# Sums of squares and root ahead of output projection and gelu, rotary product ahead of norm steps

**Profiler page.** How to read it: one execution, slowest core, us unless ns; L and a number is a source line. 1 busy time by engine, 2 the same in 40 slices (tenths; PEclk the granted TensorE clock), 3 DMA queues, 4 the chain that set the end, 5 groups by cost and what they waited for, 6 DMA issues and landing times.

```text
span 4025.5 us, 166527 instructions
## 1 busy us (share of the span) xinstructions
PE 3718.3 (92%) x68864; PEld 2418.3 (60%) x68864; DVE 2873.8 (71%) x4194; ACT 2837.4 (70%) x4629; POOL 2597.6 (65%) x1946
## 2 busy tenths in 40 slices
PE   6989968999999999999999999999999999999997
PEld 2444426666666666666666666666666666666664
DVE  5666536777777777777777777777777777777774
ACT  3666656777777777677777777777677777777774
POOL 3212127776787777777776867667777777777672
PEclk6999978999999999999999999999999999999998
DMA  0000016555555555555555555555555555555553
GB/s 30 2 3 3 3 49 179 159 163 154 165 160 160 162 150 161 160 156 164 156 160 152 172 156 159 155 148 168 152 168 157 155 159 165 160 160 161 149 155 97
DMA packets 371435, 548.41 MB, mean 136 GB/s; under 512 B 57696, under 2 KB 268256, under 8 KB 370272
## 3 DMA queue, kind: packets, MB, share of 16 engines
q1 hardware_dynamic: 370272, 537.37, 46.7%
q10 hardware_dynamic: 384, 0.00, 0.0%
HBM read 21.50 MB, written 4.19 MB: 6 GB/s over the span
## 4 chain that ended last, share of the span: by engine, by line
PE 45%; DVE 14%; issue 7%; DMA 6%; ACT 5%; SPq 5%; POOL 3%; DVEq 0%; POOLq 0%; ACTq 0%
PE s_psum L1396 7%; PE ov_psum L1426 5%; DVE qk_t L1588 4%; PE ow_psum L1449 4%; PE qk_psum L1488 3%; SPq L998 3%; PE t_psum L1437 3%; PE ov_psum L1375 3%; PE qk_psum L1499 3%; DMA swapped<-xn 3%; DMA v_sh<-v_in 3%; DVE z L1573 2%; PE qk_psum L1340 2%; PE qk_psum L1342 2%; PE qk_psum L1341 2%
## 5 line engine op out<-in xcount | busy, mean ns | idle before, releaser
L1117 POOL TENSOR_TENSOR swapped<-swapped,rope 128x512 f32<-128x512 f32 x768 | 1124.8, 1485 | 872.1 <-DMA swapped<-xn 861.5
L1588 DVE SCALAR_TENSOR_TENSOR qk_t<-norms,z 128x1024 f32<-128x1024 f32 x384 | 615.3, 1602 | 12.8 <-DMA norms<-rnx 9.0
L1213 ACT ACTIVATE v_in<-t_psum 128x512 f32<-128x512 f32 x384 | 228.2, 594 | 508.2 <-PE t_psum L1364 508.1
L1123 POOL TENSOR_TENSOR z<-z,swapped 128x512 f32<-128x512 f32 x384 | 581.7, 1515 | 0.0
L1595 DVE TENSOR_REDUCE mx<-s_psum 128x8 f32<-128x512 f32 x384 | 265.6, 692 | 370.0 <-PE s_psum L1396 365.3
L1125 POOL TENSOR_TENSOR z<-z,swapped 128x512 f32<-128x512 f32 x384 | 516.7, 1345 | 0.0
L1573 DVE TENSOR_TENSOR z<-qk_psum,rope 128x1024 f32<-128x1024 f32 x384 | 466.3, 1214 | 2.7 <-ACT xn L1178 2.4
L1426 PEld LDWEIGHTS ov_psum<-v_sh,pT 64*32 64x32 f32 x12288 | 324.6, 106 | 204.4 <-issue 204.0
L1178 ACT ACTIVATE xn<-qk_psum 128x1024 f32<-128x1024 f32 x384 | 391.9, 1021 | 72.6 <-PE qk_psum L1342 69.0
L1426 PE MATMUL ov_psum<-v_sh,pT 64*32 64x65 f32 x12288 | 382.6, 220 | 41.3 <-DMA v_sh<-v_in 18.4
L1183 ACT ACTIVATE ln_std<-xn 128x1024 f32<-128x1024 f32 x384 | 407.2, 1061 | 12.2
(11 more groups left out here) (157 smaller groups left out, 8060.2 us busy)
## 6 DMA issues: line engine op xcount, KB each, us to landing
swapped<-xn SPq DMA_DIRECT2D x768, 256.0 KB
norms<-rnx SPq DMA_DIRECT2D x1536, 128.0 KB
v_sh<-v_in SPq DMA_DIRECT2D x384, 195.0 KB
v_sh<-v_in SPq DMA_DIRECT2D x288, 65.0 KB
stage<-in_w_qkv SPq DMA_DIRECT2D x68, 128.0 KB
ln_x<-xres SPq DMA_DIRECT2D x48, 128.0 KB
ln_x<-xres SPq DMA_DIRECT2D x48, 127.8 KB
w_o<-in_w_o SPq DMA_DIRECT2D x12, 256.0 KB, 3.3
```

Source lines behind the costliest of these rows:

```text
L1117: pool.tensor_tensor(x, x, rope[:, q, 1, :], ALU.mult).then_inc(other_ready, 1)
L1123: pool.tensor_tensor(z[:, k, 0, :], z[:, k, 0, :], swapped[:, k, 0, :], ALU.add).then_inc(z_ready, 1)
L1588: dve.scalar_tensor_tensor(qk_t[:, k, :, WIN:WIN + S], rnb[:, k, :, :], RN_CLAMP, z[:, k, :, :], ALU.max, ALU.mult).then_inc(qk_ready, 1)
```

**Old kernel.**

| what | value |
| --- | --- |
| time, median of three runs | 4021.91 us |
| profiled execution | 4027.31 us |
| its span | 4025.5 us |
| TensorE matmul busy | 3718.3 us (92%) |
| TensorE weight load busy | 2418.3 us (60%) |
| VectorE busy | 2873.8 us (71%) |
| ScalarE busy | 2837.4 us (70%) |
| GpSimd busy | 2597.6 us (65%) |

**Task.**

```python
def attn_layer(x, Wqkv, qs, ksc, Wo):
    q, k, v = (sh(t) for t in jnp.split(x @ Wqkv, 3, -1))    # 16 heads of 64
    q = l2norm(q) * qs
    k = l2norm(k) * ksc
    q = q * cos * scale + rotate_half(q) * sin * scale
    k = k * cos * inv + rotate_half(k) * sin * inv
    out = local_attention(q, k, v)     # windows of 32, each looks one window back
    return out.transpose(0, 2, 1, 3).reshape(b, n, INNER) @ Wo

def ffn_layer(x, g, bln, W1, b1, W2, b2):
    xn = (x - mean) / jnp.sqrt(var + 1e-05) * g + bln
    a, gate = jnp.split(xn @ W1 + b1, 2, -1)                 # 341 columns each
    return a * jax.nn.gelu(gate, approximate=False) @ W2 + b2

for i in range(6):
    x = attn_layer(shift_tokens(x), ...) + x
    x = ffn_layer(shift_tokens(x), ...) + x
```

**Change tried.** On TensorE the sums of squares go ahead of the output projection in the gelu slot. On ScalarE all three steps of the root go ahead of the gelu and its table loads there, and the copy of `pT` of that slot goes to VectorE. On VectorE the rotary product `own_part` goes ahead of `center` and `keep_variance`, in every slot that has them.

```diff
@@ ScalarE slot
-                    if span.live(s - 3):
+                    if span.live(s - 3) and burst is None:
                         copy_pt(l, s - 3)
                     if burst is not None:
+                        if span.live(s):
+                            for part_of in range(3):
+                                root_of(l, s, part_of)
                         act.preload_act_table_set("gelu_and_others")
                         gates(l * B + burst)
                         act.preload_act_table_set("natural_log_exp_and_others")
-                    if span.live(s):
+                    if span.live(s) and burst is None:
                         root_of(l, s, 0)
                         root_of(l, s, 1)
                     if span.live(s - 4) and burst is None:
                         copy_ot(l, s - 4)
-                    if span.live(s):
+                    if span.live(s) and burst is None:
                         root_of(l, s, 2)
@@ TensorE slot
+                    gelu = span.batch(s, 8) is not None
+                    if gelu and span.live(s):
+                        sum_squares(l, s, span)
                     if not after_gelu and span.live(s - 5):
                         out_proj(l, s - 5)
-                    if span.live(s):
+                    if not gelu and span.live(s):
                         sum_squares(l, s, span)
@@ VectorE
+                def copy_pt(l, n):
+                    dve.wait_ge(pt_done, l * U + n + 1)
+                    dve.tensor_copy(flat(pT[:, :, :]), t_psum[:, :]).then_inc(pt_read, 1)
@@ VectorE slot
+                    if span.batch(s, 8) is not None and span.live(s - 3):
+                        copy_pt(l, s - 3)
+                    if span.live(s):
+                        own_part(l, s)
                     b = span.batch(s, 1)
                     if b is not None:
                         center(l * B + b)
                     b = span.batch(s, 2)
                     if b is not None:
                         keep_variance(l * B + b)
-                    if span.live(s):
-                        own_part(l, s)
```

**After the run.** Faster: a run takes 0.61% less time than it did.

The changed kernel takes 3997.3 us, the median of seven runs (3986.07 to 4008.79), against 4021.91 us for the kernel before. The ratio is 0.9939, with a 95% interval of 0.9913 to 0.9965: the kernel is faster by 0.6%, or about 25 us.

A forecast was written before the change was run, and what follows sets the result against it. The prediction took TensorE, busy for 92% of the span, to bound the kernel. 0.45 us lost and 0.7 us won gave -0.25 us a batch, over 48 batches -12 us: 4010 us, range 3986 to 4034 us.

The forecast's parts named there:

- The rotary term: Two slots after each gelu: the up projection's wait for the rotary product nearly vanishes, winning 0.7 us a batch.
- The gelu slot's part: Gelu slot: between 0.9 us lost and 0.2 us won, 0.45 us a batch lost on average.
- The incomplete step: Gelu slot: the output projection, put behind the sums of squares, falls on TensorE's path; 1.02 us, some 0.9 us net.
- VectorE's wait of 1.53 us for the root: Gelu slot: root formed before the gelu, so VectorE's Newton step no longer waits 1.53 us; it starts about 0.6 us earlier.
- The copy of pT on VectorE: Gelu slot: the copy, moved to VectorE, falls into its idle time; a like copy takes 0.69 us.
- The way to the other side: Gelu slot: whole 0.9 us lost, gelu ends about 1 us later, delaying next squares; +0.4 us a batch, 4041 us.

**Why the prediction came out as it did.**

The prediction was 4010 us with a range of 3986 to 4034 us; 3997.3 us were measured. The direction and both terms' signs held. The gain was about 25 us and not 12, as the larger term was forecast too small; the time still fell into a range that is 48 us wide, but a change of under 0.5% had been called more likely than the 0.6% measured. One step of the reasoning was incomplete.

The main cause of the gain is the rotary product's place ahead of the norm's mean and variance steps on VectorE, in the two slots after each gelu. The up projection on TensorE writes the buffer that the rotary product empties, and that product stood behind a norm step of 0.68 us whose result TensorE wants only afterwards, for the scores. With this reordering alone the kernel took 3974.51 us against 4022.1 us, ratio 0.9879.

- **The rotary term, forecast as 0.7 us won a batch: right in mechanism, too small.** With the rotary product moved alone it measured 48 us over 48 batches, 1.0 us each. The 0.72 us was the sum of TensorE's listed waits. A matmul's row runs past the moment at which the next can start, so the idle time counted from its end falls short of what can be won: in two slots the listed 0.50 and 0.24 us were 0.60 and 0.40 us of gain when measured from the start of the matmul before to the start of the one that waited.
- **The gelu slot's part (sums of squares ahead of the output projection, root ahead of the gelu, copy of pT on VectorE), forecast as 0.45 us lost a batch: right in sign, and about right in size.** Alone it took the kernel from 4022.1 to 4033.79 us (ratio 1.0033, interval 1.0014 to 1.0052), 0.28 us a batch. On top of the rotary order it was 3997.3 us against 3974.51 us, 0.47 us a batch; the intervals don't tell whether that is more than the loss alone. That 0.45 us lies in between is in part luck: it was a guess between 0.9 us lost and 0.2 us won, on a path that was not the only one.
- **The incomplete step is the reason given for that loss.** The prediction said that the output projection, put behind the sums of squares, falls on TensorE's path with some 0.9 us. It does: from the start of the gelu slot's sums to the next o_t, which the next sums wait for, it was 9.21 us in the changed kernel and 8.29 us with TensorE's order put back. But that kernel had the ratio 0.9933, no different from 0.9939. What the forecast left out is the second thing that the next sums wait for, ScalarE's squares. With the root ahead of the gelu, ScalarE stands idle for 1.1 us a batch until the sums are there, the gelu ends 1.9 us later, and the next squares are there 9.22 us after the sums, whatever TensorE's order. The two paths are equally long, and either alone holds TensorE up. Putting the root back behind the gelu as well, in the kernel with TensorE's old order, brought 0.9933 down to 0.9838. What the root's place costs beside TensorE's new order was not run.
- **VectorE's wait of 1.53 us for the root, forecast to shrink to some use: it vanished, and its use was hidden.** With TensorE's old order and the root ahead, o_t came 8.29 us after the sums, against 8.91 us with the rotary product moved alone, so VectorE's side was 0.6 us sooner; the squares at 9.22 us then came last. In the changed kernel the values' result from TensorE came last on VectorE instead: its wait for it in that slot grew from 0.26 to 1.31 us in the mean.
- **The copy of pT on VectorE, forecast to fall into idle time: it does, and it helps.** The kernel with the rotary order and this copy, and the root behind the gelu, took 3962.32 us against 4027.09 us, ratio 0.9838 (0.9825 to 0.9852); with the rotary order alone it was 0.9879 (0.9856 to 0.9902). The copy takes 0.68 us on VectorE and frees ScalarE of 0.57 us; the root is ready sooner, VectorE's wait for it falls from 1.5 to 1.0 us, and o_t comes 0.26 us sooner.
- **The way to the other side, a later gelu that delays the next squares,** named the path that was left out of the forecast, but added it as 0.2 us behind TensorE's 0.9. The two run side by side, and only the longer one counts. With both there, the loss was not large enough to outweigh 1.0 us.

One thing stays open. In the profiled executions the three slots of the changed kernel give 0.85 us a batch, 41 us in all, and the medians 25 us. The profiled execution of the changed kernel is 11 us faster than its median, and that of the kernel before 5 us slower than its own; where the other executions differ isn't seen, as one of each kernel has a trace. A part of the scatter can lie ahead of the stack, where nothing was changed. From 500 to 560 us TensorE's granted clock (the mean of its two levels, 2.4 and 1.2 GHz, as a share of the higher) is 0.87 in the kernel before, 0.88 in the changed one and 0.72 in the one with the rotary product moved alone, and the stack's first maximum of the scores comes at 609.28, 609.75 and 617.84 us.

**What to carry to other kernels.**

Order the operations of an engine by who waits for them: a step that frees a buffer for the busiest engine goes ahead of one whose result is wanted later, and this alone was worth 1.2%. An operation that needs another engine's result is a poor thing to put ahead of a long block that doesn't need it: the block inherits the wait, and what stands behind the block is late as well. Where an operation waits for two engines, follow both paths: if they are equally long, taking back the change on one shows nothing, and that doesn't clear it. A wait that is long on the page is no measure of what its end brings; look for what comes second to last at the same place.

**What was not expected of the hardware.**

The idle time that the profile lists before a matmul falls short of the gap that can be closed, by 0.11 to 0.17 us each time here, since consecutive matmul rows overlap by that much. The product of the norms and the rotated values on VectorE, the same operation at the same size, took 1.21 us at its shortest and 2.37 us at its longest before the change, and 1602 ns in the mean of 384; which other traffic makes it long was not tried.
